# A decoder block's opening taken apart into steps of every engine, with half of the first normalisation on VectorE, the output bias later, and matmuls without a reader added to waits

### What is the reference?

```python
xn = (x - mu) * jax.lax.rsqrt(var + 1e-05) * ln_gamma + ln_beta
q = (xn @ Wq.T + bq).reshape(b, t, h, dh)
k = (xn @ Wk.T + bk).reshape(b, t, h, dh)
v = (xn @ Wv.T + bv).reshape(b, t, h, dh)
p = (pos_emb @ Wpos.T).reshape(2 * t - 1, h, dh)
content_score = jnp.einsum('bthd,bshd->bhts', q + u_bias, k)
pos_score = _rel_shift(jnp.einsum('bthd,phd->bhtp', q + v_bias, p))
attn = jax.nn.softmax((content_score + pos_score) / math.sqrt(dh), axis=-1)
ctx = jnp.einsum('bhts,bshd->bthd', attn, v).reshape(b, t, d)
return ctx @ Wout.T + bout          # then x = layernorm(x + this)
```

### What was edited?

The opening becomes steps in the engines' lists. x comes in four DMAs in place of two, and the projections' weights come ahead of the position embeddings. VectorE normalises quarters 1 and 3 of x, ScalarE quarters 0 and 2. The first queries are multiplied after two transposed quarters, ahead of the last two transposes, and their jobs stand ahead of the keys'; the table's second half leaves the ten first jobs. The output bias is computed between the score units, after the jobs of the second group, and the sum of x and bias on GpSimd follows the third unit. TensorE gets matmuls without a reader: eight in the opening (`fill`), three of 240 columns inside each of the eight `pv` steps, and other counts of `warm` around the cross-attention. The orders of the later steps change in many places. The diff is cut to its core.

```diff
@@ -77,18 +77,21 @@
 
 
 KEY_HI, KEY_LO, QUERY_HI, QUERY_LO = range(4)
-JOBS = ([("table", 0, 0, 0), ("table", 0, 1, 0)]
+JOBS = ([("table", 0, 0, 0)]
         + [("query", 0, g, s) for g in (0, 1) for s in (0, 1)]
-        + [("key", e, g, 0) for g in (0, 1) for e in (0, 1)]
+        + [("key", e, g, 0) for e in (0, 1) for g in (0, 1)]
+        + [("table", 0, 1, 0)]
         + [("query", 0, g, s) for g in (2, 3) for s in (0, 1)]
         + [("key", e, g, 0) for g in (2, 3) for e in (0, 1)]
         + [("query", 1, g, s) for g in range(4) for s in (0, 1)])
-FIRST_JOBS, SECOND_JOBS = 10, 18
-JOBS_DVE = [n for n in range(len(JOBS)) if n < FIRST_JOBS and n % 2 == 1]
-JOBS_ACT = [n for n in range(len(JOBS)) if n not in JOBS_DVE]
+JOB_BANKS = (2, 0, 1, 3, 4, 2, 5, 7, 6)
+XT_BANKS = (0, 1, 3, 4)
+K_BANKS = (7, 6)
+FIRST_JOBS, SECOND_JOBS = 9, 18
 CQ = TI // CI
 PAIR_SLOTS = 3
 CW_SLOTS = 6
+FILL_PV, FILL_COLS = 3, 240
...
         PE_STEPS = steps("""
-            job10 job11 job12 scores0 job13 scores1 job14 job15 shift0 scores2 job16 job17 shift1 query1 scores3
-            shift2 job18 scores4 job19 job20 shift3 job21 scores5 shift4 scores6 job22 job23 shift5 scores7
-            job24 shift6 scores8 job25 value0 shift7 scores9 value1 scores10 shift8 shift9 pv0 pv1 scores11 pv2
-            shift10 pv3 scores12 shift11 ctxT0 ctxT1 scores13 shift12 attn0 scores14 shift13 attn1 scores15
-            warm6 norm0 warm3 norm1 warm2 cross0 shift14 cross1 probs0 warm5 shift15 mix0 probs1 mix1 warm5 pv4
-            pv5 next0 pv6 next1 lg0 pv7 lg1 warm3 ctxT2 gate_up0 gate_up1 ctxT3 attn2 attn3 gate_up2 cwT0 down0
-            gate_up3 norm2 norm3 gate_up4 cross2 gate_up5 probs2 cross3 down1 mix2 gate_up6 down2 probs3 down3
-            mix3 next2 gate_up7 lg2 gate_up8 down4 next3 down5 lg3 down6 gate_up9 gate_up10 down7 down8 cwT1
-            down9 gate_up11 gate_up12 gate_up13 gate_up14 down10 gate_up15 down11 down12 gate_up16 gate_up17
-            down13 down14 down15 down16 down17""")
+            xT0 xT1 fill1 table0 fill2 query0 xT2 fill3 fill2 job0 xT3 key0 job1 key1 job2 job3 job4 job5 job6
+            job7 job8 job9 job10 job11 job12 scores0 job13 scores1 job14 job15 shift0 job16 job17 scores2 query1
+            vbias0 shift1 vbias1 scores3 job18 shift2 scores4 job19 job20 shift3 scores5 job21 shift4 job22
+            scores6 job23 shift5 job24 scores7 shift6 scores8 job25 value0 shift7 scores9 shift8 value1 scores10
+            shift9 pv0 pv1 pv2 scores11 pv3 shift10 ctxT0 scores12 shift11 scores13 shift12 ctxT1 attn0 scores14
+            shift13 attn1 scores15 norm0 warm2 warm3 norm1 cross0 warm3 shift14 warm4 cross1 probs0 warm5
+            shift15 mix0 probs1 warm6 warm2 mix1 warm3 pv4 pv5 next0 pv6 next1 pv7 lg0 lg1 warm4 gate_up0 ctxT2
+            attn2 ctxT3 gate_up1 gate_up2 attn3 cwT0 down0 gate_up3 gate_up4 norm2 norm3 cross2 cross3 gate_up5
+            probs2 down1 mix2 gate_up6 down2 probs3 down3 mix3 next2 gate_up7 lg2 gate_up8 down4 next3 down5 lg3
+            down6 down7 gate_up9 down8 gate_up10 cwT1 down9 gate_up11 gate_up12 gate_up13 gate_up14 down10
+            gate_up15 down11 down12 gate_up16 gate_up17 down13 down14 down15 down16 down17""")
         ACT_STEPS = steps("""
-            job10 job11 job12 job13 job14 job15 shift0 job16 job17 query1 shift1 shift2 job18 job19 job20 shift3
-            job21 shift4 job22 job23 shift5 job24 shift6 job25 value0 shift7 value1 shift8 shift9 shift10 ctxT0
+            picks0 xh0 xT0 xT1 xh2 table0 query0 xT2 job0 xT3 key0 key1 job2 job4 job6 job8 job9 job10 job11
+            job12 job13 job14 job15 job16 shift0 job17 vbias0 query1 shift1 job18 shift2 job19 job20 shift3
+            shift4 job21 job22 job23 shift5 job24 shift6 job25 value0 shift7 value1 shift8 shift9 shift10 ctxT0
             shift11 ctxT1 shift12 shift13 attn0 attn1 norm0 norm1 cross0 shift14 probs0 cross1 shift15 probs1
-            mix0 mix1 next0 next1 router0 ctxT2 gate_up0 gate_up1 ctxT3 gate_up2 cwT0 attn2 gate_up3 attn3 norm2
-            norm3 cross2 gate_up4 gate_up5 probs2 gate_up6 cross3 probs3 mix2 next2 gate_up7 mix3 gate_up8 next3
-            router1 gate_up9 gate_up10 cwT1 gate_up11 gate_up12 gate_up13 y0 gate_up14 gate_up15 gate_up16
+            mix0 mix1 next0 next1 router0 ctxT2 gate_up0 gate_up1 ctxT3 cwT0 gate_up2 gate_up3 attn2 attn3 norm2
+            norm3 cross2 gate_up4 probs2 gate_up5 gate_up6 cross3 probs3 mix2 next2 gate_up7 gate_up8 mix3 next3
+            router1 gate_up9 gate_up10 cwT1 gate_up11 gate_up12 gate_up13 gate_up14 y0 gate_up15 gate_up16
             gate_up17 y1 y2 y3""")
         DVE_STEPS = steps("""
-            scores0 scores1 scores2 query1 scores3 scores4 scores5 scores6 scores7 scores8 value0 scores9 value1
+            stats0 stats1 qbias0 stats2 xh1 stats3 xh3 table0 query0 key0 job1 job3 key1 job5 job7 scores0
+            scores1 scores2 query1 vbias1 scores3 scores4 scores5 scores6 scores7 scores8 value0 scores9 value1
             pv0 scores10 pv1 pv2 scores11 pv3 scores12 scores13 attn0 attn1 scores14 cross0 scores15 cross1 mix0
             mix1 pv4 pv5 pv6 pv7 router0 pick0 hidden0 attn2 attn3 hidden1 hidden2 hidden3 cross2 cross3 hidden4
             mix2 hidden5 hidden6 mix3 hidden7 hidden8 router1 pick1 hidden9 y0 hidden10 hidden11 hidden12
             hidden13 hidden14 y1 hidden15 hidden16 hidden17 y2 y3""")
         POOL_STEPS = steps("""
-            shift0 shift1 shift2 shift3 shift4 shift5 shift6 shift7 shift8 pv0 shift9 pv1 pv2 pv3 shift10
-            shift11 attn0 attn1 shift12 shift13 shift14 shift15 mix0 mix1 pv4 rest0 rest1 pv5 pv6 pv7 attn2
-            attn3 hidden1 hidden2 hidden3 mix2 hidden4 hidden5 mix3 hidden6 rest2 hidden7 rest3 hidden8 y0
-            hidden10 hidden11 hidden12 hidden13 y1 hidden14 hidden15 hidden16 hidden17 y2 y3""")
-
+            power0 power1 power2 power3 consts0 zero1 wffn0 shift0 shift1 shift2 residual0 shift3 shift4 shift5
+            shift6 shift7 shift8 shift9 pv0 pv1 pv2 pv3 shift10 shift11 attn0 attn1 shift12 shift13 shift14
+            shift15 mix0 mix1 pv4 rest0 pv5 rest1 pv6 pv7 attn2 attn3 hidden1 hidden2 hidden3 mix2 hidden4
+            hidden5 rest2 mix3 hidden6 hidden7 rest3 hidden8 y0 hidden10 hidden11 hidden12 hidden13 y1 hidden14
+            hidden15 hidden16 hidden17 y2 y3""")
+
+
+        JOBS_DVE, JOBS_ACT = ([n for stage, n in order if stage == "job"] for order in (DVE_STEPS, ACT_STEPS))
...
-            return (0, 1, 2, 5)[n % 4] if n < FIRST_JOBS else 6 + n % 2 if n < SECOND_JOBS else 7 - n % 2
+            return JOB_BANKS[n] if n < FIRST_JOBS else 6 + n % 2 if n < SECOND_JOBS else 7 - n % 2
...
-            for g in range(G):
-                sp.dma_start(x_sb[:, g * GN:(g + 1) * GN, :], x[:, g * GN:(g + 1) * GN, :]).then_inc(x_in[g], 16)
+            for q in range(Q):
+                sp.dma_start(x_sb[:, q * QN:(q + 1) * QN, :], x[:, q * QN:(q + 1) * QN, :]).then_inc(x_in[q], 16)
...
-            for q in range(Q):
-                power(q, q)
-            pool.wait_ge(xh_ready, Q)
-            nc.gpsimd.memset(qd[:, 1].rearrange("p h c g s t -> p (h c g s t)").bitcast(U32), 0).then_inc(qd_zero, 1)
-            pool.wait_ge(act_warm, 1)
...
+            def residual():
+
+                for q in range(Q):
+                    pool.wait_ge(xh_ready[q], 1)
+                pool.wait_ge(bias_ready, 1)
+                nc.gpsimd.tensor_tensor(x_sb[:, :, :], x_sb[:, :, :], rw[:, 1:2, :].broadcast_to([P, B, D]),
...
+            act.dma_start(wp[:, :, :], w_proj.rearrange("p (n c) -> p n c", n=5)).then_inc(wp_in, 16)
             act.dma_start(pe_sb[:, :], pos_emb).then_inc(pe_in, 16)
-            act.dma_start(wp[:, :, :], w_proj.rearrange("p (n c) -> p n c", n=5)).then_inc(wp_in, 16)
...
-            norm(0, 0, xh, x_sb, xh_ready)
-            for q in range(Q):
-                if q + 1 < Q:
-                    norm(q + 1, q + 1, xh, x_sb, xh_ready)
+            def x_columns(q):
+
+                act.wait_ge(cl_in, 16)
                 act.wait_ge(xT_ps, q + 1)
                 batches = slice(q % 2 * GN, (q % 2 + 1) * GN)
                 nc.scalar.activation(xnT_i[:, batches, q // 2, :],
-                                     ps[:, (0, 1, 7, 4)[q], 0:QN * T].rearrange("p (b i) -> p b i", i=TI), ACT.Identity,
-                                     bias=cl[:, 5:6], scale=cl[:, 4:5]).then_inc(xnT_ready, 1)
-                if q == 1:
-                    act.wait_ge(p_ps, 1)
-                    split_hi(kp_c[:, 0, B * T:KPT], ps[:, 2, 0:POS]).then_inc(kp_hi, 1)
+                                     ps[:, XT_BANKS[q], 0:QN * T].rearrange("p (b i) -> p b i", i=TI), ACT.Identity,
+                                     bias=cl[:, 5:6], scale=cl[:, 4:5]).then_inc(xnT_ready[q], 1)
+
+            def table_head():
+
+                act.wait_ge(p_ps, 1)
+                split_hi(kp_c[:, 0, B * T:KPT], ps[:, 2, 0:POS]).then_inc(kp_hi, 1)
+
```

(246 more changed lines are left out.)

18 lines of the change are left out of this document (5 added, 13 removed).

### What does the profiler show before the change?

How to read it: one execution, slowest core, us unless ns; L and a number is a source line. 1 busy time by engine, 2 the same in 40 slices (tenths; PEclk the granted TensorE clock), 3 DMA queues, 4 the chain that set the end, 5 groups by cost and what they waited for, 6 DMA issues and landing times.

```text
span 155.0 us, 5019 instructions
## 1 busy us (share of the span) xinstructions
PE 131.4 (85%) x2050; PEld 103.0 (66%) x2053; DVE 112.8 (73%) x343; ACT 86.1 (56%) x164; POOL 89.4 (58%) x92
## 2 busy tenths in 40 slices
PE   6669879979999896989968499998999998999920
PEld 2234337767889896987536397875888987878920
DVE  5915817989899879899869216996499589978360
ACT  3997643899999663387692411455554532522212
POOL 7659990339686585565957531040847922197921
PEclk9999999999999999999999755999999999999996
DMA  4670042310042750000001300002561000555202
GB/s 150 182 280 0 0 101 62 82 36 6 21 103 53 185 105 4 4 4 4 2 0 36 123 4 4 0 5 102 196 205 46 0 2 8 144 198 190 86 0 68
DMA packets 8138, 10.86 MB, mean 70 GB/s; under 512 B 1579, under 2 KB 5267, under 8 KB 7987
## 3 DMA queue, kind: packets, MB, share of 16 engines
q1 hardware_dynamic: 7539, 10.02, 22.3%
q10 hardware_dynamic: 576, 0.53, 1.0%
HBM read 7.85 MB, written 0.59 MB: 54 GB/s over the span
## 4 chain that ended last, share of the span: by engine, by line
PE 46%; DVE 25%; ACT 13%; issue 7%; DMA 5%; SPq 1%; POOL 1%; ACTq 0%; POOLq 0%; DVEq 0%
PE ps L827 43%; DVE pm L695 7%; DVE nmf L706 3%; ACT moe_c L558 2%; DVE pm L698 2%; ACT ph L562 2%; ACT xh L506 2%; DMA x_sb<-in_x 2%; PE ps L927 2%; DMA pl<-cw_d 2%; DVE st L636 2%; ACT q_c L486 2%; ACT q_dn L532 1%; SPq L388 1%; DMA cw_d<-cwT 1%
## 5 line engine op out<-in xcount | busy, mean ns | idle before, releaser
L444 POOL TENSOR_TENSOR pl<-moe_c,ph 128x1024 f16<-128x1024 f32 x16 | 34.0, 2132 | 17.4 <-ACT ph L562 17.4
L827 PEld LDWEIGHTS ps<-qd,kp 128*128 128x128 f16 x768 | 23.9, 98 | 2.5 <-ACT q_dn L532 1.2
L827 PE MATMUL ps<-qd,kp 128*128 128x32 f16 (+1 forms) x768 | 25.0, 193 | 0.7 <-ACT q_dn L532 0.7
L454 POOL TENSOR_TENSOR ph<-ph,pl 128x512 f32<-128x512 f32 x16 | 20.3, 1281 | 8.6 <-DMA pl<-cw_d 7.6
L404 POOL TENSOR_TENSOR rstd<-ve,half 128x2 f32<-128x2 f32 x16 | 11.1, 692 | 23.9 <-DVE ve L641 23.8
L695 DVE TRANSPOSE_TENSOR_REDUCE pm<-ps 128x32 f32<-128x1024 f32 x16 | 19.9, 1246 | 4.9 <-PE ps L827 4.6
L610 ACT ACTIVATE ph<-ps 128x512 f32<-128x512 f32 x18 | 10.6, 597 | 16.9 <-PE ps L827 16.9
L558 ACT ACTIVATE moe_c<-ps 128x1024 f32<-128x1024 f32 x16 | 16.4, 1028 | 6.1 <-PE ps L827 4.7
L827 PE MATMUL ps<-moe_c,ph 128*128 128x128 f32 x144 | 18.6, 278 | 0.8 <-issue 0.4
L827 PEld LDWEIGHTS ps<-moe_c,ph 128*128 128x128 f32 x144 | 17.5, 191 | 2.1 <-issue 1.6
L562 ACT ACTIVATE ph<-ps 128x1024 f16<-128x1024 f32 x16 | 16.5, 1030 | 0.0
(11 more groups left out here) (123 smaller groups left out, 249.6 us busy)
## 6 DMA issues: line engine op xcount, KB each, us to landing
pl<-cw_d SPq DMA_DIRECT2D x32, 128.0 KB, 3.0
qd<-q_dn SPq DMA_DIRECT2D x32, 64.0 KB, 2.0
ph<-in_w_ffn SPq DMA_DIRECT2D x1, 1152.0 KB, 5.1
moe_c<-in_w_down SPq DMA_DIRECT2D x1, 576.0 KB, 5.4
x_sb<-in_x SPq DMA_DIRECT2D x2, 256.0 KB, 3.3
out<-pl SPq DMA_DIRECT2D x4, 128.0 KB, 1.8
wp<-in_w_proj ACTq DMA_DIRECT2D x1, 320.0 KB, 4.3
kp_c<-in_ctx_t SPq DMA_DIRECT2D x1, 308.0 KB
```

The costliest lines, as they stand in the source:

```text
L444: nc.gpsimd.tensor_tensor(lo, p32[:, u % 2, :].rearrange("p (n i) -> p n i", i=CI), hi, ALU.subtract).then_inc(p_lo, 1)
L454: nc.gpsimd.tensor_tensor(hh[:, k % 3, :], gu[:, k % 3, :], cwr[:, n % CW_SLOTS, :], ALU.mult).then_inc(hid_ready, 1)
L827: return nc.tensor.matmul(o, w, r, start=start, stop=stop, skip_group_check=True)
```

### What were the times without the change?

| | us |
|---|---|
| median of 2 runs | 158.62 (157.33 and 159.9) |
| profiled execution, its own time | 156.8 |
| its span in the trace | 155.0 |
| TensorE busy | 131.4 (85%) |
| VectorE busy | 112.8 (73%) |
| ScalarE busy | 86.1 (56%) |
| GpSimd busy | 89.4 (58%) |

### What was predicted before the run?

The end was taken to hang on the opening's waits and on TensorE's idle, then half-clock stretch around 87 to 97 us. 158.6 - 3.0 (opening, net of bias) + 1.4 (fills) - 2.2 (clock) = 154.8, stated as 154.3 us, range 150.0 to 158.5.

### What happened to the run time?

New time over old: 1.061, so slower.

The changed kernel took 169.99 us (median of 11, 166.51 to 173.44) where the kernel before, timed beside it, took 160.01 us (median of 10, 157.04 to 161.02). The ratio is 1.061, with a 95% interval of 1.050 to 1.072. Ratios here compare the undisturbed executions of each kernel, so they can differ a little from the quotient of two medians. The profiled execution of the changed kernel took 168.53 us, with a span of 166.6 us.

The account below looks back on a forecast made before the run.

Parts of the forecast that it names:

- the price of a fill: Value sums on TensorE: 0.12 us per 240-column matmul without a reader, 1.4 us for the twelve in the first four sums.
- The clock: After TensorE's idle time around 87 to 97 us: full clock would save about 4.5 us; half counted, 2.2 us.
- The opening's gain: Before the first score unit: query halves some 2 us earlier, first scores near 19 us, not 22.47; about 3.5 us gained.
- The bias: Output bias moved from the opening to between score units: charged 0.5 us, leaving the opening a net 3.0 us.
- The orders of the later steps: Reordered steps after the opening: counted as nothing.
- The way to the other side: Clock falls anyway, fills and bias fully on the chain, middle waits for PSUM banks: about 160 us; slower by over 2%: 0.08.

### Why was the prediction wrong?

A gain of about 4 us was forecast, to 154.3 us, with 150.0 to 158.5 us as range. The changed kernel took 170.0 us instead, 6.1% more than the kernel before.

**The main cause is the tile shape of the 24 fills in the value sums**, the matmuls without a reader. The value sums work on weights of 128*64 (rows by columns), and each fill loads 128*128, so each changes the shape twice. A head with a fill lasted 0.37 us against about 0.06 us without one, and a value sum 1.93 us against 1.01 us. At full clock the eight sums come to 7.4 us more; at half clock a sum took 2.92 us with fills and 1.68 us without. Put alone into the kernel before, these fills cost 5.6%; the same fills on 128*64 weights cost 1.2%, with 1.25 to 1.32 us for a sum. On why a change of shape costs so much, the Trainium skill (TensorEngine Tiling (Array Packing), Key Properties) says that changing the tiling mode, not just the tile, drains TensorE. The trace agrees: the step from a 128*64 matmul to a 128*128 one took 0.11 us, and that between two of one shape 0.03 to 0.04 us. Wider weights as such are not the reason: 48 score matmuls, each with 128*128 weights of its own, took 1.56 us together, 0.03 us for one.

In the changed kernel itself the share of the fills is less sharp. With their weights made 128*64 it took 163.26 us as median, but its four executions lie at 159.25, 160.27, 166.25 and 166.71 us, and the two short ones had the higher clock (0.973 and 0.983, against 0.937 and 0.936). With the fills taken out it took 165.94 us, 4.2% more than the kernel before. In that trace the experts began 6.9 us earlier than with the fills, of which 2.8 us were lost again behind.

**The term that failed first is the price of a fill.** The forecast took 0.12 us, worked out from a run of 512-column matmuls back to back, and charged only the twelve in the first four sums, 1.4 us. Such a run has no change of shape in it. The measured price in place was 0.31 us, 7.4 us for all 24. How much of it fell into waits is not settled: in the kernel before TensorE stood idle for 1.7 us within the first four sums, and in the changed kernel not at all. The trace of before already held the number that was missing: where a value sum hands over to the scores, 0.11 us pass (56.04 to 56.15 us).

**The clock gave nothing back.** The forecast counted half of 4.5 us for a clock that the fills might keep up. The fills with 128*128 weights didn't keep it up: it fell at 59.7 us, after five us in which TensorE was busy with value sums and fills, again at 73.3 us, and from 94 to 107 us. But the clock alone doesn't explain the loss. A second trace of the unchanged kernel had as much half-clock time, about 20 us, and a span of 157.8 us against 166.6 us. How much of the time is at half clock differs between executions of one and the same kernel (its mean granted clock lay between 0.889 and 0.959), and a forecast shouldn't have been built on a single trace. The shape of the fills may act on the clock as well: put alone into the kernel before, the 128*128 fills had 0.878 to 0.917 in four executions, the 128*64 fills 0.942 to 0.973 in six. So part of the distance between 5.6% and 1.2% may be clock: the sums at full clock give 5.2 us of it, and the medians are 7.3 us apart. Why the clock differs no run shows.

**The opening's gain was right in its first step and wrong in its last.** The query halves came 1.9 us earlier, as forecast (2 us), but the first scores only 1.8 us earlier, not 3.5. With the new opening alone and the bias left in its old stretch, the first scores started 0.2 us earlier than before (one trace), so nearly the whole lead came from taking the bias out. Ahead of the first scores TensorE still has the table's second half and the first three of the later query jobs (18.27 to 20.66 us in the trace), each behind a copy of the job two before it on one of two PSUM banks. TensorE goes from there into the scores without idle time, so the queue, and not the DMA, set their start.

**The bias was charged 0.5 us and cost about 2.4% where it was put in these runs.** With the new opening alone and the bias between the units the kernel took 1.034 of the time before, with the bias early 1.010; from the third to the fifth maximum it took 10.1 us with the late bias and 7.1 us in the kernel before. Two of these 3 us are a small subtraction on VectorE that took 2.12 us instead of 0.17, beside a rest on GpSimd. In the changed kernel the sum of x and bias also makes GpSimd's rests run back to back: the subtraction took 1.94 us, and the lead of 1.8 us had turned into a lag of 0.3 us by the seventh unit. With that sum moved behind the value sums (and no fills) the seventh maximum came 1.5 us earlier. The Trainium skill (SBUF — State Buffer, SBUF: two separate sides) says that a VectorE operation with two SBUF inputs and a GpSimd one that reads SBUF exclude each other for a whole instruction. The trace agrees: in the changed kernel the subtraction, with two such inputs, ended with the GpSimd operation that had started 0.20 us before it.

**The orders of the later steps were counted as nothing, and stay open in part.** The changed kernel without the fills still took 4.2% more. The new opening with the late bias alone took 3.4% more, and with the late orders as well 3.3%, so those from the fifth value sum on add nothing that shows. One cost among the units does show: in the thirteenth the small subtraction took 2.13 us, with the fills and without them, where the kernel before has 0.17 us, and the lag of the maxima grew by 2.0 us there; what brings GpSimd's rest to that moment is open. The losses don't add up: 5.6% for the fills alone and 4.2% for the rest give more than the 6.1% of both. The order of the score units was not tried by itself, and how the parts overlap was not settled.

The way to the other side that the forecast named, at about 160 us, had the right parts (fills and bias on the chain, a clock that falls all the same) but not their sizes. It also put the loss of the opening's gain down to waits for PSUM banks in the middle, where the traces show the subtraction beside GpSimd's rests.

### What carries over to other kernels?

A matmul that nobody reads isn't free inside a stream of small ones: give it the tile shape of its neighbours, and price it by a place in the trace where the shape changes, not by a run of its own kind. A step taken out of an opening that waits and put between units that are paced by two engines can cost more than it did; look at which engine's long operations it moves together. Before a stretch at half clock is counted as a gain to be had, a second trace of the same kernel tells whether it is always there.

### What was not expected of the hardware?

The same 24 fills of 240 columns cost 5.6% with 128 columns of weights and 1.2% with 64, in an otherwise unchanged kernel, and the granted clock was lower with the wide ones (0.878 to 0.917, against 0.942 to 0.973). And two executions of the same kernel had TensorE at 1.2 GHz for about 10 and about 20 us ahead of their last microseconds, with spans of 155.0 and 157.8 us.
